# GpSimd takes over half of a group's one-hot tiles in a graph kernel, and their ring grows from four groups to seven

## The chip, the cores and the metric

One core of one Trainium2 chip. The time is the device time of one execution in microseconds (us), the median of three runs. TensorE is the matrix engine (PE in the profile, PEld its weight loads), VectorE is DVE, ScalarE is ACT, GpSimd is POOL, and SyncE (SP) only issues DMAs.

## The reference

The input is a graph of 3125 nodes with 256 features and 50,000 edges that are sorted by their destination. Four blocks follow each other, each on a layer norm of `x` and added to `x`: a graph layer with edge features and an MLP, a mixture of 16 experts, a second graph layer that keeps the 32 largest features of a node, and a mixture of 8 experts. The change touches the sums over edges in the two graph layers:

```python
# first graph layer
msg_in = jnp.concatenate([nodes[senders], edges], axis=-1)
agg = jax.ops.segment_sum(msg_in @ W_message, receivers, num_segments=total_nodes)
...
# second graph layer
summed = jax.ops.segment_sum(h_sparse[src], dst, num_segments=n)
```

## The kernel before

The kernel is one program in stages with a barrier of all engines between them: the norm of the input and the tables (to about 36 us of the span), **O0** (the edge sums of the first graph layer, with the MLP of each tile of 128 nodes as soon as the tile's sums are final), routing and experts, a stage that mixes the experts' rows and makes the sparse rows, **O1** (the edge sums of the second graph layer, with what follows per tile), routing and experts again, and the last mix. O0 and O1 are both written by `sums_and_nodes` with the class `Sums`.

The 50,000 edges are cut into 98 groups of 512 (`NG`, four columns of 128 edges, `GC` = 4), taken from the last to the first. As the edges are sorted, the destinations of a group lie in a window of 128 nodes; `base_row` holds the window's start and `rel_tab` every edge's place in it. Per group `o`:

- GpSimd (`gather`, L761) issues four indirect DMAs (L766), one per column, each of which fetches the 128 source rows that `src_tab` names into the ring `G` of eight groups (`GR`). Ahead of the first it waits until the group eight back is summed (L764).
- In O0, SyncE loads the group's edge features into the ring `EA` of four (`load_edges`).
- VectorE (`hot`, L785) compares a row of the numbers 0 to 127 (`iota_w`) with `rel_tab` and so makes four one-hot tiles of 128x128 in a single instruction of 128x512 (L790), in the ring `OH` of four groups (`HR`). It does so two groups ahead: `add` of group `o` begins with `hot` of group `o + 2`.
- TensorE (`products`, L770) waits for the one-hot tiles, the edge features, the four gathers and a free bank of PSUM, and multiplies: eight products of 128x128 over the gathered rows and, in O0, four over the edge features (L781). Then `summed` is raised.
- VectorE (`add`, L795) adds the bank to the window of `sumT` (L802) and raises `added`.

The queue of GpSimd in these stages holds nothing but the gathers: a loop over all groups (L852). The queues of TensorE, VectorE and ScalarE interleave three or four groups per step with the steps of the node tiles, in an order written out by hand (`NodeMlp`, `NeighbourMeans`). Tiles that `Sums` holds are named with O0 or O1 in the profile: `O0G`, `O0OH`, `O0ps_sums`. The stage that mixes the experts' rows between O0 and O1 has the names `m0...`; there GpSimd has gathers (L1549) and elementwise work (L1569, L1571, L1608, L1612) in one queue.

Of the kernel before, what the change touches and what calls it, by code (L numbers as in the profile page):

```python
# [7 lines left out]
P = 128  # L8
# [3 lines left out]
ALU = mybir.AluOpType  # L12
# [5 lines left out]
GC = 4  # L18
GU = 7
GR = 8  # L20
HR = 4
ER = 4
BU = 4
FAR = 1.0e6
# [2 lines left out]
def build(nc, a, out):  # L27
# [8 lines left out]
    NG = -(-E_N // GE)  # L36
# [43 lines left out]
    with ExitStack() as ctx:  # L80
        def sb(name, shape, dt=F32, c=ctx):
            return c.enter_context(nc.sbuf_tensor(name, shape, dt))

        def pb(name, shape, c=ctx):
            return c.enter_context(nc.psum_tensor(name, shape, F32))
# [3 lines left out]
        def sem(name):  # L89

            step_sems.append(nc.alloc_semaphore(name=name))
            return step_sems[-1]

        def held_sem(name):

            return ctx.enter_context(nc.semaphore(name))
# [22 lines left out]
        iota_w = sb("iota_w", [P, P])  # L119
# [3 lines left out]
        rel_tab = sb("rel_tab", [P, NG + 1, GC])  # L123
# [271 lines left out]
        def segment_sums(tag, rows_dram, with_edges):  # L395

            halves = 3 if with_edges else 2
            with ExitStack() as c:
# [114 lines left out]
                @block.tensor  # L513
                def _(pe):
                    with when(pe, mixed_flag):
                        if with_edges:
                            pe.wait_ge(ones_set, 1)

                        def body(i, first):
                            for s in range(GU):  # L520
                                pe.wait_ge(hot_ready, i * GU + s + 1)
                                if with_edges:
                                    pe.wait_ge(edges_in[s], (i + 1) * 16)
                                pe.wait_ge(gathered[s], (i + 1) * 16 * GC)
                                if not first:
                                    pe.wait_ge(added, i * GU + s + 1 - GU)
                                products(pe, s).then_inc(summed, 1)

                        in_loops(pe, body)

                        def wide(g):
                            if with_edges:
                                pe.wait_ge(w_edge, (g + 1) * 16)
                            hold(pe, "pe", w_gath, (g + 1) * 16 * GC)

                        def window(g, w, n):
                            pe.wait_ge(w_hot, n)
                            products(pe, 0).then_inc(w_sum, 1)

                    wide_groups(pe, wide, window)  # L540

                @block.vector
                def _(dve):
                    with when(dve, mixed_flag):
# [12 lines left out]
                        def body(i, first):  # L557
                            for s in range(GU):

                                if not (first and s < GU - 1):  # L560
                                    dve.wait_ge(summed, i * GU + s + 2 - GU)
                                hot(i * GU + s + 1, (s + 1) % GU).then_inc(hot_ready, 1)
                                base = dve.value_load(base_row[0:1, ds(i * GU + s, 1)], min_val=0, max_val=NPAD)
                                dve.wait_ge(summed, i * GU + s + 1)
                                if not (first and s == 0):
                                    dve.wait_ge(added, i * GU + s)
                                add(base, s).then_inc(added, 1)

                        hot(0, 0).then_inc(hot_ready, 1)
                        if with_edges:  # L570
                            nc.vector.memset(EA[:, :, :, DE:P], 1.0).then_inc(ones_set, 1)
# [89 lines left out]
        class Stores:  # L661


            def __init__(self, tag):
                self.free = [sem(f"{tag}slot_stored{u}") for u in range(TU)]
# [70 lines left out]
        class Sums:  # L736

            def __init__(self, tag, c, rows_dram, with_edges):  # L740
                self.rows_dram, self.with_edges, self.halves = rows_dram, with_edges, 3 if with_edges else 2
                self.G = sb(tag + "G", [P, GR, GC, D], F32, c)
                self.EA = sb(tag + "EA", [P, ER, GC, P], F32, c) if with_edges else None
                self.OH = sb(tag + "OH", [P, HR, GC, P], F32, c)
                self.ps = [pb(f"{tag}ps_sums{b}", [P, 512], c) for b in range(2)]
                self.gathered = [held_sem(f"{tag}gathered{s}") for s in range(GR)]
                self.edges_in = [sem(f"{tag}edges_in{s}") for s in range(ER)]
                self.hot_ready, self.summed, self.added, self.ones_set = (
                    sem(tag + n) for n in ("hot_ready", "summed", "added", "ones_set"))

            def load_edges(self, sp, o):
                g, s = NG - 1 - o, o % ER
# [8 lines left out]
            def gather(self, pool, o):  # L761
                g, s = NG - 1 - o, o % GR
                if o >= GR:
                    pool.wait_ge(self.summed, o + 1 - GR)  # L764
                for k in range(GC):
                    pool.indirect_dma_start(out=self.G[:, s, k, :], out_offset=None, in_=self.rows_dram,  # L766
                                            in_offset=bass.IndirectOffsetOnAxis(ap=src_tab[:, g, k:k + 1], axis=0)
                                            ).then_inc(self.gathered[s], 16)

            def products(self, pe, o):  # L770
                r, h, e = o % GR, o % HR, o % ER
                pe.wait_ge(self.hot_ready, o + 1)
                if self.with_edges:
                    pe.wait_ge(self.edges_in[e], (o // ER + 1) * 16)
                pe.wait_ge(self.gathered[r], (o // GR + 1) * 16 * GC)
                if o >= 2:
                    pe.wait_ge(self.added, o - 1)
                for half in range(self.halves):
                    for k in range(GC):
                        rows = self.EA[:, e, k, :] if half == 2 else self.G[:, r, k, half * P:(half + 1) * P]  # L780
                        last = nc.tensor.matmul(self.ps[o % 2][:, half * P:(half + 1) * P], rows, self.OH[:, h, k, :],  # L781
                                                start=(k == 0), stop=(k == GC - 1))
                last.then_inc(self.summed, 1)

            def hot(self, dve, o):  # L785
                if o >= NG:
                    return
                if o >= HR:
                    dve.wait_ge(self.summed, o + 1 - HR)
                nc.vector.tensor_tensor(  # L790
                    self.OH[:, o % HR, :, :], iota_w[:].unsqueeze(1).to_broadcast([P, GC, P]),
                    rel_tab[:, NG - 1 - o, :].unsqueeze(2).to_broadcast([P, GC, P]),
                    ALU.is_equal).then_inc(self.hot_ready, 1)

            def add(self, dve, o):  # L795
# [1141 lines left out]
```

## Time and profile before

| | |
|---|---|
| median of three runs | 1857.59 us (1856.8 to 1863.58) |
| profiled execution | 1858.26 us |
| span of its profile | 1856.5 us |
| mean granted TensorE clock | 0.826 |
| busy share of the span | TensorE 67%, VectorE 41%, ScalarE 21%, GpSimd 59% |
| gathers of O0, first to last start | 36.4 to 539.8 us |
| gathers of O1, first to last start | 1087.2 to 1585.1 us |

The profiled execution is one of the program's executions on the chip; the span runs from its first to its last instruction. A line such as L766 is a line of the kernel. In a group of instructions, `x392` is their number, then follow their busy time, the mean of one in ns, and the engine's idle time ahead of them with what ended it; "issue" is idle time in which the engine waited for nothing that the profile shows. The granted clock is a share of TensorE's full speed.

### The profile page before, as it was taken

The page shows a single profiled execution, that of the slowest core. Times are in us where ns is not written, and L with a number is a line of the kernel's source. Part 1 is how long each engine was busy: PE and PEld are TensorE (multiplying, and loading weights), DVE is VectorE, ACT ScalarE, POOL GpSimd, SP SyncE. Part 2 cuts the span into 40 slices and gives each one's busy share as a digit, 9 for nine tenths or more (in the row PEclk, how much of TensorE's full clock was granted, in tenths as well). Part 3 has the DMA queues.
Part 4 walks back from the last instruction along what each step waited for, and adds up shares of the span by engine and source line. Part 5 has one row for each costly group of instructions (what it writes and reads, how often), then busy time and mean ns, then how long its engine had stood idle before and what let it go on. Part 6 is the DMA issues. An engine that isn't in the chain of part 4 may idle for free. (4 is left out here: it accounts for less than half of the span.)

```text
span 1856.5 us, 29312 instructions
## 1 busy us (share of the span) xinstructions
PE 1245.4 (67%) x7947; PEld 1107.8 (60%) x7948; DVE 754.6 (41%) x2238; ACT 399.1 (21%) x1320; POOL 1097.3 (59%) x1166
## 2 busy tenths in 40 slices
PE   1778888888873399999455535566556666369920
PEld 1777888888762289999322225565555555259910
DVE  5235555555543601111299932222232222364434
ACT  3011122122101034444344400000000000015533
POOL 4777777777740132222587647777777777134456
PEclk9899999999985799999765667778887777579965
DMA  7444444444430199999322143333333333114455
GB/s 224 131 131 128 131 137 136 133 139 137 134 97 9 53 343 353 350 352 346 106 83 79 59 159 105 108 113 109 112 113 108 113 111 108 30 54 131 129 144 161
DMA packets 204098, 264.53 MB, mean 142 GB/s; under 512 B 75202, under 2 KB 155092, under 8 KB 203722
## 3 DMA queue, kind: packets, MB, share of 16 engines
q0 software_dynamic: 48192, 131.35, 24.6%
q1 hardware_dynamic: 152850, 129.13, 21.3%
q10 hardware_dynamic: 2936, 2.59, 0.6%
q8 instruction: 58, 0.95, 0.2%
q14 instruction: 62, 0.51, 0.1%
HBM read 231.24 MB, written 32.04 MB: 142 GB/s over the span
## 5 line engine op out<-in xcount | busy, mean ns | idle before, releaser
L766 POOL DMA_INDIRECT O0G<-n_rows,src_tab x392 | 385.3, 983 | 140.9 <-issue 129.4
L766 POOL DMA_INDIRECT O1G<-sparse_rows,src_tab x392 | 379.8, 969 | 131.2 <-issue 125.7
L781 PE MATMUL O1ps_sums<-O1OH,O1G 128*128 128x128 f32 x1568 | 280.9, 353 | 211.7 <-issue 142.8
L781 PEld LDWEIGHTS O1ps_sums<-O1OH,O1G 128*128 128x128 f32 x1568 | 260.8, 260 | 231.7 <-issue 186.7
L781 PE MATMUL O0ps_sums<-O0OH,O0G 128*128 128x128 f32 x1568 | 213.2, 293 | 90.4 <-DMA O0G<-n_rows,src_tab 78.0
L781 PEld LDWEIGHTS O0ps_sums<-O0OH,O0G 128*128 128x128 f32 x1568 | 198.7, 206 | 102.9 <-issue 78.1
L802 DVE TENSOR_TENSOR sumT<-sumT,O1ps_sums 128x256 f32 x98 | 41.3, 422 | 372.8 <-PE O1ps_sums L781 372.8
L1388 POOL DMA_INDIRECT e0xs<-token_rows,e0idx x64 | 60.5, 946 | 206.2 <-ACT e0idx L1457 204.8
L802 DVE TENSOR_TENSOR sumT<-sumT,O0ps_sums 128x384 f32 x98 | 54.2, 553 | 240.9 <-PE O0ps_sums L781 240.9
L1414 PE MATMUL e0ps_h<-e0xT,e0W 128*128 128x128 f32 x1024 | 127.6, 279 | 2.3 <-DMA e0W<-in_L_ffn_w 2.3
L1669 PE MATMUL m0ps_d<-w_dense,m0nT 128*128 128x512 f32 x100 | 84.4, 993 | 59.9 <-ACT m0nT L1642 59.9
L1414 PEld LDWEIGHTS e0ps_h<-e0xT,e0W 128*128 128x128 f32 x1024 | 122.2, 196 | 2.6 <-DMA e0W<-in_L_ffn_w 2.5
L1428 PE MATMUL e0ps_y<-e0W,e0hidT 128*128 128x256 f32 x512 | 121.2, 380 | 0.0
L1509 DVE TENSOR_TENSOR e0ys<-e0ps_y,e0b_rows 128x256 f32<-128x256 f32 x64 | 27.2, 424 | 228.1 <-PE e0ps_y L1428 228.1
L781 PE MATMUL O0ps_sums<-O0OH,O0EA 128*128 128x128 f32 x784 | 109.9, 286 | 0.0
L1388 POOL DMA_INDIRECT e1xs<-token_rows,e1idx x56 | 55.4, 989 | 91.9 <-ACT e1idx L1457 90.2
L781 PEld LDWEIGHTS O0ps_sums<-O0OH,O0EA 128*128 128x128 f32 x784 | 102.4, 204 | 0.0
L1428 PEld LDWEIGHTS e0ps_y<-e0W,e0hidT 128*128 128x128 f32 x512 | 92.8, 191 | 10.0
L1471 ACT ACTIVATE e0hidT<-e0ps_h,b_cols 128x128 f32<-128x128 f32 x256 | 73.0, 368 | 94.9 <-PE e0ps_h L1414 94.9
L987 PE MATMUL O0ps<-O0hT,w_mlp 128*128 128x128 f32 x600 | 83.6, 286 | 5.2 <-ACT O0hT L960 3.1
L1763 ACT ACTIVATE O1lhs<-sumT 128x256 f32<-128x256 f32 x25 | 10.3, 416 | 337.3 <-DVE sumT L802 337.3
L987 PEld LDWEIGHTS O0ps<-O0hT,w_mlp 128*128 128x128 f32 x600 | 77.0, 201 | 6.6 <-ACT O0hT L960 3.9
(301 smaller groups left out, 1938.6 us busy)
## 6 DMA issues: line engine op xcount, KB each, us to landing
e0W<-in_L_ffn_w SPq DMA_DIRECT2D x128, 512.0 KB, 5.8
O0EA<-in_edge_attr SPq DMA_DIRECT2D x97, 128.0 KB, 2.6
expert_out<-e0ys SPq DMA_DIRECT2D x64, 128.0 KB, 5.2
expert_out<-e1ys SPq DMA_DIRECT2D x56, 128.0 KB, 1.9
O0G<-n_rows,src_tab POOLq DMA_INDIRECT x392, 2.8
O1G<-sparse_rows,src_tab POOLq DMA_INDIRECT x392, 2.7
e1W_all<-in_L_ffn_w SPq DMA_DIRECT2D x16, 256.0 KB, 6.5
n_rows<-NR SPq DMA_DIRECT2D x5, 640.0 KB, 3.8
```

Of the source, the lines that this page charges most:

```text
L766: pool.indirect_dma_start(out=self.G[:, s, k, :], out_offset=None, in_=self.rows_dram, in_offset=bass.IndirectOffsetOnAxis(ap=src_tab[:, g ...
L781: last = nc.tensor.matmul(self.ps[o % 2][:, half * P:(half + 1) * P], rows, self.OH[:, h, k, :], start=(k == 0), stop=(k == GC - 1))
L802: nc.vector.tensor_tensor(window, window, self.ps[o % 2][:, 0:self.halves * P].rearrange("p (h w) -> p h w", h=self.halves), ALU.add).then ...
L987: last = nc.tensor.matmul(ps_l[:, m * P:(m + 1) * P], w_mlp[:, l, k, m * P:(m + 1) * P], hT[:, s, k, :], start=(k == 0), stop=(k == K2 - 1))
L1388: pool.indirect_dma_start(out=xs[:, s, :], out_offset=None, in_=token_dram, in_offset=bass.IndirectOffsetOnAxis(ap=idx[:, s:s + 1], axis=0 ...
L1414: last = nc.tensor.matmul(ps_h[:, s % 2, j * P:(j + 1) * P], W1[:, s, k, j * P:(j + 1) * P], xT[:, s, k, :], start=(k == 0), stop=(k == K2 ...
L1428: last = nc.tensor.matmul(ps_y[:, s % 2, 0:D], hidT[:, s, j, :], rows, start=(j == 0), stop=(j == FJ - 1))
L1471: last = nc.scalar.activation(hidT[:, s, j, :], ps_h[:, s % 2, j * P:(j + 1) * P], func, bias=b1_cols[:, ds(e * FJ + j, 1)])
L1509: nc.vector.tensor_tensor(ys[:, s, :], ps_y[:, s % 2, 0:D], tile_of(b2_rows, e), ALU.add).then_inc(y_ready, 1)
L1669: last = nc.tensor.matmul(ps_d[:], nT[:, s, k, :], w_dense[:, k, :], start=(k == 0), stop=(k == K2 - 1))
L1763: nc.scalar.activation(self.lhs[:, s, :, :], sumT[:, 0:K2, ds(node_tile(t) * P, P)], ACT.Copy).then_inc(S["lhs_ready"], 1)
```

## The change

GpSimd makes the one-hot tiles of the columns 2 and 3 of each group: behind its third gather of a group, and again behind the fourth, it issues a `tensor_scalar` with `is_equal`, 128x128, that compares `iota_w` with one column of `rel_tab`. Ahead of the first of the two, from the eighth group on, it waits until the group seven back is summed. The second raises a new semaphore, `late_hot_ready`, for which TensorE waits as well. VectorE's comparison covers the columns 0 and 1 alone (128x256). The ring `OH` has seven groups. Both stages are changed, as both use `Sums`.

```diff
-HR = 4
+HR = 7
...
-                self.hot_ready, self.summed, self.added, self.ones_set = (
-                    sem(tag + n) for n in ("hot_ready", "summed", "added", "ones_set"))
+                self.hot_ready, self.late_hot_ready, self.summed, self.added, self.ones_set = (
+                    sem(tag + n) for n in ("hot_ready", "late_hot_ready", "summed", "added", "ones_set"))
...
                     pool.indirect_dma_start(out=self.G[:, s, k, :], out_offset=None, in_=self.rows_dram,
                                             in_offset=bass.IndirectOffsetOnAxis(ap=src_tab[:, g, k:k + 1], axis=0)
                                             ).then_inc(self.gathered[s], 16)
+                    if k == GC // 2 and o >= HR:
+                        pool.wait_ge(self.summed, o + 1 - HR)
+                    if k >= GC // 2:
+                        last = nc.gpsimd.tensor_scalar(self.OH[:, o % HR, k, :], iota_w[:], rel_tab[:, g, k:k + 1], None, ALU.is_equal)
+                last.then_inc(self.late_hot_ready, 1)
 
             def products(self, pe, o):
                 r, h, e = o % GR, o % HR, o % ER
                 pe.wait_ge(self.hot_ready, o + 1)
+                pe.wait_ge(self.late_hot_ready, o + 1)
...
                 nc.vector.tensor_tensor(
-                    self.OH[:, o % HR, :, :], iota_w[:].unsqueeze(1).to_broadcast([P, GC, P]),
-                    rel_tab[:, NG - 1 - o, :].unsqueeze(2).to_broadcast([P, GC, P]),
+                    self.OH[:, o % HR, 0:GC // 2, :], iota_w[:].unsqueeze(1).to_broadcast([P, GC // 2, P]),
+                    rel_tab[:, NG - 1 - o, 0:GC // 2].unsqueeze(2).to_broadcast([P, GC // 2, P]),
                     ALU.is_equal).then_inc(self.hot_ready, 1)
```

## Rows read from the trace of the kernel before

**Rows 1.** The page: GpSimd's busy tenths in 40 slices of the span.
```profile
POOL 4777777777740132222587647777777777134456
```

**Rows 2.** The gathers' line L766: ns min/median/max, and landings.
```profile
L766 POOL DMA_INDIRECT O0G<-n_rows,src_tab x392: 942/946/2035, 36.4 to 539.8; - x196
...
DMA to landing us min/median/max: 2.6/2.7/9.2
```

**Rows 3.** Groups of instructions on GpSimd, the two costliest.
```profile
L766 POOL DMA_INDIRECT O0G<-n_rows,src_tab x392 | 385.3, 983 | 140.9 <-issue 129.4 <-PE O0ps_sums L781 11.6
L766 POOL DMA_INDIRECT O1G<-sparse_rows,src_tab x392 | 379.8, 969 | 131.2 <-issue 125.7 <-PE O1ps_sums L781 5.5
```

**Rows 4.** Timeline: first and last gather of O0 and O1 (start, us, what).
```profile
36.43 2.04 POOL L766 DMA_INDIRECT O0G<-n_rows,src_tab  x1 [21.87 <-issue]
...
539.82 0.95 POOL L766 DMA_INDIRECT O0G<-n_rows,src_tab  x1 [0.30 <-issue]
...
1087.20 1.24 POOL L766 DMA_INDIRECT O1G<-sparse_rows,src_tab  x1 [12.10 <-issue]
...
1585.11 0.95 POOL L766 DMA_INDIRECT O1G<-sparse_rows,src_tab  x1 [0.30 <-issue]
```

**Rows 5.** Waits from 137 to 440 us: total us, times, longest us.
```profile
POOL O0G L766 <- PE O0ps_sums L781: 8.5, 28, 0.3
```

**Rows 6.** Waits from 1100 to 1580 us.
```profile
PE O1ps_sums L781 <- DVE O1OH L790: 41.8, 29, 2.1
...
POOL O1G L766 <- PE O1ps_sums L781: 5.5, 18, 0.3
```

**Rows 7.** Windows: length, busy us (instructions) PE, PEld, DVE, ACT, POOL; clock, DMA.
```profile
36.00:137.00 101.00, 72.40 (x503) 69.45 (x504) 28.64 (x60) 5.91 (x17) 76.53 (x80) 0.92 0.51 133
...
238.00:339.00 101.00, 87.77 (x701) 83.61 (x700) 55.51 (x165) 19.47 (x61) 77.33 (x78) 0.97 0.49 135
...
1190.00:1290.00 100.00, 64.46 (x368) 60.51 (x368) 28.23 (x75) 5.89 (x18) 76.18 (x79) 0.76 0.39 112
```

**Rows 8.** Timeline: VectorE's last addition of each stage.
```profile
545.87 0.55 DVE L802 TENSOR_TENSOR sumT<-sumT,O0ps_sums 128x384 f32 x1 [1.60 <-PE O0ps_sums L781]
...
1590.74 0.42 DVE L802 TENSOR_TENSOR sumT<-sumT,O1ps_sums 128x256 f32 x1 [2.76 <-PE O1ps_sums L781]
```

**Rows 9.** Timeline of GpSimd at the start: copies (CAST) and tensor_scalars.
```profile
4.97 0.28 POOL L257 CAST iota_w<-iota_i 128x128 f32<-128x128 int32 x1
5.20 0.20 POOL L258 CAST win_off<-offi 128x25 f32<-128x25 int32 x1
5.37 0.32 POOL L259 TENSOR_SCALAR row<-rowid 128x25 f32<-128x25 int32 x1
5.75 0.33 POOL L260 TENSOR_SCALAR row_far<-rowid 128x25 f32<-128x25 int32 x1
```

**Rows 10.** Timeline of GpSimd in the mixing stage.
```profile
932.73 1.00 POOL L1549 DMA_INDIRECT m0Y<-expert_out,m0gidx  x1 [0.30 <-issue]
933.75 0.74 POOL L1569 TENSOR_TENSOR m0H<-m0Y,m0own 128x256 f32<-128x256 f32 x1
...
936.02 0.91 POOL L1612 TENSOR_TENSOR m0XB<-X,ln_rows 128x256 f32<-128x256 f32 x1
937.15 1.02 POOL L1549 DMA_INDIRECT m0Y<-expert_out,m0gidx  x1 [0.23 <-issue]
```

**Rows 11.** Groups of instructions on VectorE: the comparison, another of 128x256.
```profile
L790 DVE TENSOR_TENSOR O1OH<-iota_w,rel_tab 128x512 f32<-128x512 f32 x98 | 66.2, 677 | 4.6 <-PEq L102 3.8
...
L1056 DVE TENSOR_TENSOR O0hT<-O0hT,O0yT 128x256 f32<-128x256 f32 x50 | 20.8, 415 | 10.4 <-ACT O0yT L948 10.4
```

**Rows 12.** Timeline of O1: a comparison and the gather that starts inside it.
```profile
1316.95 0.69 DVE L790 TENSOR_TENSOR O1OH<-iota_w,rel_tab 128x512 f32<-128x512 f32 x1
1317.13 1.33 POOL L766 DMA_INDIRECT O1G<-sparse_rows,src_tab  x1 [0.30 <-issue]
```

## The prediction

> **What bounds the kernel now.** I read the page's busy slices first, then the costliest groups of GpSimd, then its timeline inside the two long stages. The slices show two plateaus of GpSimd at 7 tenths [rows 1]; these are the stages O0 and O1, in which it gathers the source rows of 98 groups with four indirect DMAs each, 392 per stage. Seventy-odd per cent busy looks as if a quarter of the engine were free. It is not. A gather takes 946 ns in the median [rows 2], and between two of them stands a pause of 0.30 us. Take O0: the groups' idle time of 140.9 us [rows 3] less the 21.87 us ahead of the first gather [rows 4] is 119.0 us over 391 pauses, 0.304 us each. O1: 131.2 less 12.10 is 119.1 us, again 0.305 us each [rows 3, 4]. So the pause is a fixed part of an indirect DMA, and no idle time is left over. In O0 the first gather starts at 36.43 and the last ends at 539.82 + 0.95 = 540.77: 504.3 us, 5.15 us a group; in O1 from 1087.20 to 1586.06: 498.9 us, 5.09 us a group [rows 4].
>
> Two entries seem to say the contrary, GpSimd waiting for TensorE's sums 28 times in the middle of O0 and 18 times in O1 [rows 5, 6]. Their longest wait is 0.3 us, which is the pause: a sum merely fell into it. GpSimd never waits for a free slot of its ring, so TensorE keeps up with it. TensorE is close in O0 (87.8 us busy of 101) and far off in O1 (64.5 of 100) [rows 7]. Behind the last gather VectorE's last addition starts 5.1 us later in O0 (545.87) and 4.7 us later in O1 (1590.74) [rows 4, 8]: no backlog is worked off there. Both stages therefore last as long as GpSimd's queue plus a fixed tail, and whatever is added to that queue is added to the kernel, one for one.
>
> **What the change adds.** Per group, two tensor_scalar instructions of 128x128 stand in GpSimd's queue, one behind the third gather and one behind the fourth: 196 per stage, 392 in all. Behind each of them wait the next gather and so the group's landing and TensorE's products.
>
> No such instruction is in the trace. Its duration from the nearest rows: a tensor_scalar of 128x25 takes 0.32 us; a plain copy takes 0.20 us at 128x25 and 0.28 us at 128x128, so the 103 more columns cost 0.08 us [rows 9]. Together 0.40 us. The rows differ from the new instruction in reading integers and in taking a constant, not a column of rel_tab; I put nothing on for that.
>
> What it adds to the queue is not its duration, because it may use a part of the pause. The stage between the experts shows GpSimd mixing gathers and arithmetic: a gather that starts at 932.73 and takes 1.00 us is followed at 933.75, after 0.02 us, by an elementwise instruction; an elementwise one that ends at 936.02 + 0.91 = 936.93 is followed at 937.15, after 0.22 us, by a gather [rows 10]. So arithmetic does start in the pause, but a gather behind it still has most of its own pause to make. Added per instruction: 0.02 + 0.40 + 0.22 - 0.30 = 0.34 us. Sum: 392 x 0.34 = 133 us.
>
> The bounds. From below: the instruction vanishes in the pause, 0 us. The 0.22 us speak against it, since several microseconds of arithmetic stood ahead of that gather and its pause was still not prepared. From above: it costs as much as a two-input instruction of double its size, 0.74 us [rows 10], so 0.02 + 0.74 + 0.22 - 0.30 = 0.68 us, 267 us in all. I take 0.34 because the row of the same operation is nearest, and half of the size and one input fewer speak for less than 0.74.
>
> The Trainium skill's Perfetto Trace Analysis (GPSIMD Engine Instruction) advises to time such instructions by the spacing of their starts, as their spans in a profile are unreliable. By spacing, the tensor_scalar of 128x25 costs 5.75 - 5.37 = 0.38 us [rows 9], with the 0.08 us 0.46 us, and from gather start to gather start 0.97 + 0.46 - 1.25 = 0.18 us would be added, 71 us in all. The row that is nearest to the mixed queue speaks for the higher value: from the elementwise start at 936.02 to the gather at 937.15 are 1.13 us, 0.22 us more than its span.
>
> **What it removes.** VectorE's comparison shrinks from 128x512 (677 ns) to 128x256, which by another two-input instruction of that shape takes 415 ns [rows 11]. VectorE is 55.5 of 101 us busy in O0 and 28.2 of 100 in O1 [rows 7] and waits for TensorE, so this saves nothing of its own. It has one effect on GpSimd's queue. In O1 a comparison runs from 1316.95 to 1317.64; the gather that starts inside it at 1317.13 takes 1.33 us and not 0.95 [rows 12]. Such hits are why the gathers' mean lies above their median: (983 - 946) x 392 = 14.5 us in O0, of which the first gather's 2.04 us are 1.1, and (969 - 946) x 392 = 9.0 us in O1 [rows 2, 3, 4]. A gather loses what is left of the comparison less some 0.13 us (1317.64 - 1317.13 = 0.51 us were left and 0.38 us were lost). Chance and loss both go with the length less 0.13 us, so a 415 ns comparison costs (0.285/0.547) squared = 0.27 of it. If in both stages the comparison caused 9 us, 13 us come back. Against that, 392 new instructions are exposed to the same hits; at the gathers' former mean of 0.037 and 0.023 us they lose at most 12 us. I book both at zero and keep -13 and +12 us as ends.
>
> **What I cost at nothing, and its cover.** TensorE gets one more wait per group. The late tiles of a group are ready some 0.4 us behind its last gather's issue, while its rows land 2.7 us behind [rows 2], so the rows still come last; that cover goes only if an instruction took over 2 us. GpSimd's new wait, ahead of the first new instruction of a group, asks for the sums of seven groups back, half a group earlier than the old test for eight groups back would (the third gather stands half way). Behind it stand the rest of the gathers. As no test ever cost more than the pause, and TensorE's busy share falls from 87% to 87.8/114 = 77% in O0 when 101 us become 101 x (5.15 + 0.68)/5.15 = 114 us, it should stay open. If TensorE fell seven groups behind, each such wait would stand bare in the queue. The longer ring is only what lets GpSimd write its half ahead; VectorE, which makes its tiles two groups ahead, never needed it. TensorE's granted clock was 0.92 in the first window of O0, with 72.4 us busy of 101, 0.97 with 87.8, and 0.76 with 64.5 of 100 in O1 [rows 7]; at 0.92 the work of O0 is 87.8 x 0.97/0.92 = 92.6 us of 114, still covered.
>
> **Sum.** The profiled execution took 1858.26 us (span 1856.5 us), 0.67 us over the median of 1857.59 us. 1858.3 + 133 = 1991 us, and the same against the median to within a microsecond. I predict 1991 us. A measurement of this kernel can tell about 0.5%, 9 us, from no change.
>
> **The rivals.**
> - *Cheap instruction*: it adds 0.14 to 0.25 us, as if two starts in a row lay only 0.38 + 0.08 us apart [rows 9] and the gather came as soon (0.02 + 0.95 + 0.46 - 1.25 = 0.18), or as if it took the plain copy's 0.28 us with 0.22 us behind (0.22). 55 to 98 us: 1913 to 1956 us. For it: part of the pause is usable. Against: the nearest row of its kind is 0.12 us above the copy at equal size. 20%.
> - *Dear instruction*: reading its scalar column or comparing costs more, 0.45 to 0.65 us added, 176 to 255 us: 2034 to 2113 us. For it: no row shows a scalar taken from a tile. 18%.
> - *Locked instruction*: it reads SBUF for its whole length, and most of them meet VectorE. Elementwise instructions of GpSimd took 0.74 and 0.91 us in one and the same stage [rows 10]; 0.17 us on each of 392 is 67 us more: 2058 us. Against: VectorE is idle for almost half of O0 and most of O1. 5%. The Trainium skill's SBUF — State Buffer (Who interferes with whom) has this as an exclusive lock between a VectorE instruction with two SBUF inputs and a GpSimd one that reads, the second waiting out the first. By that the trace agrees: the gather at 1317.13 ended 0.82 us behind the comparison, its full length less 0.13 us.
> - *TensorE falls behind*: less busy, it gets the lower clock in O0 too and closes the ring of seven. At O1's 0.76 its work would be 87.8 x 0.97/0.76 = 112 of 114 us, so it only just becomes the bound; with tails some 20 us, 2011 us. 2%.
> - *No change*: all of it fits into the pause; it needs an instruction below 0.30 us and a gather that starts at once behind it. 3%, 1858 us.
> - *Faster*: in O1 TensorE waits 41.8 us for VectorE's comparison [rows 6]. If that paced the stage, half-size comparisons would give up to it back, 1816 us. This decides only where GpSimd is ahead of TensorE by more than the pause, and it never is. 2%.
>
> **Numbers.** The forecast's case (0.25 to 0.45 us added, 1956 to 2034 us) has 50%. From 1925 to 2090 us I leave out the cheapest quarter of the cheap case, the dearest of the dear, no change and faster, under two in ten. Slower by over 0.5%: 50 + 20 + 18 + 5 + 2 = 95%; within: 3%; faster: 2%.
>
> **What the next profile would show.** Gathers still of 946 ns; between the third and the fourth gather of a group, and between the fourth and the next first, a tensor_scalar of about 0.40 us that starts at once behind a gather, with about 0.22 us behind it; a group period of 5.8 us in both stages; O0 and O1 each about 67 us longer and all else as it was; gathers' mean nearer to 946 ns in O1; TensorE waiting more for landings, VectorE's comparison near 415 ns. Wrong would be: waits of GpSimd for sums above 0.3 us (the ring closes), or a pause that shrinks with the instruction inside it (cheap), or an instruction far from 0.40 us.

## The result and the profile after

The changed kernel takes 2093.03 us (median of eight runs, 2090.71 to 2096.95) against 1858.34 us: 1.1261 times as long, 95% interval 1.1247 to 1.1276. I had forecast 1991 us with a range up to 2090 us: the right direction and too small, 133 us against 235. The profiled execution has a span of 2086.6 us, 230.1 us more than before.

GpSimd's two costliest groups and the two new ones, from the page of the changed kernel (they answer to [rows 3]):

```profile
L767 POOL DMA_INDIRECT O0G<-n_rows,src_tab x392 | 393.3, 1003 | 115.1 <-issue 114.8
L767 POOL DMA_INDIRECT O1G<-sparse_rows,src_tab x392 | 390.3, 996 | 103.2 <-issue 103.2
...
L773 POOL TENSOR_SCALAR O1OH<-iota_w,rel_tab 128x128 f32<-128x128 f32 x196 | 127.8, 652 | 6.6
L773 POOL TENSOR_SCALAR O0OH<-iota_w,rel_tab 128x128 f32<-128x128 f32 x196 | 126.6, 646 | 6.5
```

The new instructions' line by itself (duration in ns, minimum, median, maximum):

```profile
L773 POOL TENSOR_SCALAR O0OH<-iota_w,rel_tab x196: 620/626/1116, 40.8 to 655.5; 128x128 f32<-128x128 f32 x196
L773 POOL TENSOR_SCALAR O1OH<-iota_w,rel_tab x196: 620/626/928, 1202.6 to 1816.3; 128x128 f32<-128x128 f32 x196
```

A tensor_scalar takes 626 ns, not the 400 that I had put together; its minimum of 620 lies so near that this is its length when nothing disturbs it. The queue from one group's third gather to the next one's, from GpSimd's timeline in O0 (start, us; answers to [rows 4, 10]):

```profile
304.49 0.96 POOL L767 DMA_INDIRECT O0G<-n_rows,src_tab  x1 [0.31 <-issue]
305.48 0.62 POOL L773 TENSOR_SCALAR O0OH<-iota_w,rel_tab 128x128 f32<-128x128 f32 x1
306.27 1.03 POOL L767 DMA_INDIRECT O0G<-n_rows,src_tab  x1 [0.17 <-issue]
307.33 0.64 POOL L773 TENSOR_SCALAR O0OH<-iota_w,rel_tab 128x128 f32<-128x128 f32 x1
308.14 1.03 POOL L767 DMA_INDIRECT O0G<-n_rows,src_tab  x1 [0.17 <-issue]
309.48 0.95 POOL L767 DMA_INDIRECT O0G<-n_rows,src_tab  x1 [0.30 <-issue]
310.73 0.95 POOL L767 DMA_INDIRECT O0G<-n_rows,src_tab  x1 [0.30 <-issue]
```

A group now takes 310.73 - 304.49 = 6.24 us where an undisturbed one took 5.00 (four times 0.95 + 0.30). Each tensor_scalar follows its gather at once, as forecast. Behind it the pause is 0.17 us and the gather 1.03 us long, together 1.20, where a gather behind a gather has 0.30 + 0.95 = 1.25. So of the pause almost nothing is won: 0.03 + 0.63 + 1.20 - 1.25 = 0.61 us are added per instruction. 392 x 0.61 = 239 us.

First and last work of GpSimd in each stage, and VectorE's last addition, from the timeline (answers to [rows 4, 8]):

```profile
36.48 1.78 POOL L767 DMA_INDIRECT O0G<-n_rows,src_tab  x1 [21.91 <-issue]
...
655.47 0.63 POOL L773 TENSOR_SCALAR O0OH<-iota_w,rel_tab 128x128 f32<-128x128 f32 x1
660.53 0.55 DVE L809 TENSOR_TENSOR sumT<-sumT,O0ps_sums 128x384 f32 x1 [2.49 <-PE O0ps_sums L788]
...
1199.03 1.01 POOL L767 DMA_INDIRECT O1G<-sparse_rows,src_tab  x1 [10.01 <-issue]
...
1816.30 0.64 POOL L773 TENSOR_SCALAR O1OH<-iota_w,rel_tab 128x128 f32<-128x128 f32 x1
1821.38 0.42 DVE L809 TENSOR_TENSOR sumT<-sumT,O1ps_sums 128x256 f32 x1 [4.92 <-PE O1ps_sums L788]
```

GpSimd's queue lasts 656.10 - 36.48 = 619.6 us in O0 (504.3 before) and 1816.94 - 1199.03 = 617.9 us in O1 (498.9): 115.3 and 119.0 us more, 234.3 in all. The tails behind it are 4.4 us each, no longer than before. That is the whole of the lost time: all else together is 4 us shorter in the profiled execution.

The waits in O0 from 150 to 500 us, and the only waits of GpSimd for sums in the whole profile (answer to [rows 5, 6]):

```profile
PE O0ps_sums L788 <- DMA O0G<-n_rows,src_tab: 69.3, 38, 3.5
```
```profile
POOL O0G L767 <- PE O0ps_sums L788: 0.4, 2, 0.2
```

TensorE waits for landings in the main, and GpSimd's two waits for sums, 0.2 us at most, are shorter than its pause: the ring never closes.

### The profile page after: what moved, and what is told of

It is laid out like the page before. It is cut to its first block and busy times, and to the rows that moved or that the text cites. A ratio compares the mean times of both kernels' runs of the same rounds, so it can differ in the third digit from the quotient of the medians.

```text
span 2086.6 us, 29801 instructions
## 1 busy us (share of the span) xinstructions
PE 1339.7 (64%) x7947; PEld 1192.0 (57%) x7948; DVE 709.0 (34%) x2238; ACT 399.5 (19%) x1320; POOL 1370.0 (66%) x1558
## 5 line engine op out<-in xcount | busy, mean ns | idle before, releaser
L788 PE MATMUL O1ps_sums<-O1OH,O1G 128*128 128x128 f32 x1568 | 333.9, 400 | 270.8 <-DMA O1G<-sparse_rows,src_tab 269.4
L788 PEld LDWEIGHTS O1ps_sums<-O1OH,O1G 128*128 128x128 f32 x1568 | 310.8, 304 | 295.6 <-issue 266.9
L767 POOL DMA_INDIRECT O0G<-n_rows,src_tab x392 | 393.3, 1003 | 115.1 <-issue 114.8
L767 POOL DMA_INDIRECT O1G<-sparse_rows,src_tab x392 | 390.3, 996 | 103.2 <-issue 103.2
L788 PE MATMUL O0ps_sums<-O0OH,O0G 128*128 128x128 f32 x1568 | 235.2, 313 | 169.1 <-DMA O0G<-n_rows,src_tab 158.0
L788 PEld LDWEIGHTS O0ps_sums<-O0OH,O0G 128*128 128x128 f32 x1568 | 217.5, 222 | 185.6 <-issue 124.6
L773 POOL TENSOR_SCALAR O1OH<-iota_w,rel_tab 128x128 f32<-128x128 f32 x196 | 127.8, 652 | 6.6
L773 POOL TENSOR_SCALAR O0OH<-iota_w,rel_tab 128x128 f32<-128x128 f32 x196 | 126.6, 646 | 6.5
L788 PE MATMUL O0ps_sums<-O0OH,O0EA 128*128 128x128 f32 x784 | 120.1, 304 | 0.0
L788 PEld LDWEIGHTS O0ps_sums<-O0OH,O0EA 128*128 128x128 f32 x784 | 113.1, 222 | 0.0
```

The lines of the kernel that those rows point to most:

```text
L773: last = nc.gpsimd.tensor_scalar(self.OH[:, o % HR, k, :], iota_w[:], rel_tab[:, g, k:k + 1], None, ALU.is_equal)
```

## The experiments

**Which part of the instruction is long: kinds1.** GpSimd's two tensor_scalars are replaced by four other kinds, one per column and stage. A memset at the start of each stage, left out here, sets the tiles of columns 2 and 3 to zero.

```diff
...
-                    if k >= GC // 2:
-                        last = nc.gpsimd.tensor_scalar(self.OH[:, o % HR, k, :], iota_w[:], rel_tab[:, g, k:k + 1], None, ALU.is_equal)
+                    to, col = self.OH[:, o % HR, k, :], rel_tab[:, g, k:k + 1]
+                    if k == 2 and self.with_edges:
+                        last = nc.gpsimd.tensor_scalar(to, iota_w[:], 64.0, None, ALU.is_equal)
+                    if k == 3 and self.with_edges:
+                        last = nc.gpsimd.tensor_scalar(to, iota_w[:], col, None, ALU.add)
+                    if k == 2 and not self.with_edges:
+                        last = nc.gpsimd.tensor_scalar(to, iota_w[:], 64.0, None, ALU.add)
+                    if k == 3 and not self.with_edges:
+                        last = nc.gpsimd.tensor_scalar(to[:, 0:P // 2], iota_w[:, 0:P // 2], col, None, ALU.is_equal)
...
```

> The changed kernel with other instructions on GpSimd in place of its two tensor_scalars, one kind per column and stage, so its sums are not those of the reference: in O0 column 2 is_equal with a constant, column 3 an add with the column of rel_tab; in O1 column 2 an add with a constant, column 3 is_equal with the column of rel_tab over 64 of 128 columns. All else is as in the changed kernel, where is_equal with the column of rel_tab over 128 columns took 0.62 us undisturbed. If the scalar that comes from a tile costs the extra 0.22 us: constant is_equal 0.40 us, constant add 0.40, add with a tile's column 0.62. If the comparison costs it: constant is_equal 0.62, both adds 0.40. If each column costs more than the copies showed (0.32 us at 25 columns, so 2.9 ns a column): all three of 128 columns 0.62 us, and the one of 64 columns 0.43. With the first two the one of 64 columns takes 0.57 us.

The four lines by themselves (ns, minimum, median, maximum; L775 the constant comparison, L777 the add of a tile's column, L779 the constant add, L781 the comparison over 64 columns):

```profile
L775 POOL TENSOR_SCALAR O0OH<-iota_w x98: 567/572/704, 41.4 to 650.8; 128x128 f32<-128x128 f32 x98
L777 POOL TENSOR_SCALAR O0OH<-iota_w,rel_tab x98: 628/630/1124, 43.3 to 652.6; 128x128 f32<-128x128 f32 x98
L779 POOL TENSOR_SCALAR O1OH<-iota_w x98: 556/558/574, 1198.0 to 1784.4; 128x128 f32<-128x128 f32 x98
L781 POOL TENSOR_SCALAR O1OH<-iota_w,rel_tab x98: 470/476/752, 1199.8 to 1786.2; 128x64 f32<-128x64 f32 x98
```

The plainest of all, the add of a constant, still takes 558 ns. The comparison adds 572 - 558 = 14 ns. A scalar out of a tile adds 626 - 572 = 54 ns to the comparison and 630 - 558 = 72 ns to the add. 64 columns fewer save 626 - 476 = 150 ns, 2.3 ns a column. So of the 0.23 us that I had missed, the columns are most, the scalar's source a minor part, the comparison nearly none. No expectation came alone: the third, by the columns, is nearest, but it had 0.43 us for 64 columns and 0.62 us for all three long ones. The kernel took 2058 us in a single run.

**The same from the short end: kinds2.** The edit is in the same place, with the same memset.

```diff
...
+                    if k == 2 and self.with_edges:
+                        last = nc.gpsimd.tensor_copy(to, iota_w[:])
+                    if k == 3 and self.with_edges:
+                        last = nc.gpsimd.tensor_scalar(to[:, 0:25], iota_w[:, 0:25], 64.0, None, ALU.add)
+                    if k == 2 and not self.with_edges:
+                        last = nc.gpsimd.tensor_scalar(to[:, 0:25], iota_w[:, 0:25], col, None, ALU.is_equal)
+                    if k == 3 and not self.with_edges:
+                        last = nc.gpsimd.tensor_scalar(to[:, 0:28], src_tab[:, 0:7, :].rearrange("p a c -> p (a c)"), 64.0, None, ALU.add)
...
```

> As before with four more kinds, and again sums that are not those of the reference: in O0 column 2 a plain copy of 128x128 floats, column 3 an add of a constant over 25 columns; in O1 column 2 is_equal with a tile's column over 25 columns, column 3 an add of a constant over 28 columns of integers. The copy: 0.28 us if the copy of integers at the start was a fair row for it. The add of a constant over 25 columns: 0.32 us if reading floats costs what reading integers cost in the row that I leaned on, 0.2 us if the integers made that row long. is_equal with a tile's column over 25 columns: 0.54 us if a fixed cost (scalar or comparison) makes the instruction long, 0.32 us if the columns do. The integers: 0.32 us by the row of before.

Its four lines, in the same columns:

```profile
L775 POOL COPY O0OH<-iota_w x98: 294/298/430, 41.5 to 583.2; 128x128 f32<-128x128 f32 x98
L777 POOL TENSOR_SCALAR O0OH<-iota_w x98: 305/307/574, 43.0 to 584.7; 128x25 f32<-128x25 f32 x98
L779 POOL TENSOR_SCALAR O1OH<-iota_w,rel_tab x98: 377/381/393, 1133.8 to 1686.9; 128x25 f32<-128x25 f32 x98
L781 POOL TENSOR_SCALAR O1OH<-src_tab x98: 313/317/572, 1135.5 to 1688.5; 128x28 f32<-128x28 int32 x98
```

The row of before that I started from was fair: 307 ns on floats, 317 on integers, 0.32 there [rows 9]. The copy was fair as a copy, 298 ns. What was not fair is to take the copy's price of a column for a tensor_scalar. The add of a constant goes from 307 ns at 25 columns to 558 at 128: 251 ns for 103 columns, 2.4 ns each, three times the copy's 0.8 [rows 9]. With a tile's scalar it goes from 381 to 626, 2.4 ns each again; its 381 ns lie nearer to the 0.32 us expected if the columns make the length than to the 0.54 of a fixed cost. With these shorter instructions the kernel took 1963 us in a single run.

**Is the loss linear in the instructions: quarter and three.** GpSimd makes one column's tile, or three, instead of two; VectorE makes the rest. The edit of quarter; three has 1 in place of 3.

```diff
...
-                    if k == GC // 2 and o >= HR:
+                    if k == 3 and o >= HR:
...
-                    if k >= GC // 2:
+                    if k >= 3:
...
-                    self.OH[:, o % HR, 0:GC // 2, :], iota_w[:].unsqueeze(1).to_broadcast([P, GC // 2, P]),
...
+                    self.OH[:, o % HR, 0:3, :], iota_w[:].unsqueeze(1).to_broadcast([P, 3, P]),
...
```

> The changed kernel with GpSimd making the tile of column 3 alone, VectorE three of four: 196 tensor_scalars in place of 392. My theory: GpSimd's queue paces O0 and O1 and every instruction in it costs its 0.61 us from end to end: 196 x 0.61 = 120 us, less some 3 us that gathers lose less to a shorter comparison: 1975 us. Rival: part of the 235 us comes from TensorE, whose granted clock fell in both stages; then the first half of the instructions costs less than the second: below 1960 us.

> The changed kernel with GpSimd making the tiles of columns 1, 2 and 3, VectorE one of four: 588 tensor_scalars. My theory: 588 x 0.61 = 360 us, less some 10 us of gathers' losses: 2208 us, as far above the changed kernel as the latter is above the one of a quarter. Rival, as before: TensorE's clock and the ring begin to cost, more than 2220 us, with waits of GpSimd for sums above the pause.

One column: 1978.73 us, 1.0653 (1.0618 to 1.0689). Two: 1.1261. Three: 2204.2 us, 1.1857 (1.1822 to 1.1892). In the kernel's time these are 121, 234 and 345 us over 1857: 121, 113 and 111 us for each further column, 0.57 to 0.62 us an instruction. By the rival the first would have cost least. It measured highest, by about as much as the intervals leave open, so the loss is linear within the noise, and no cost of the ring or of TensorE's clock shows. In the profile with three columns GpSimd's waits for sums are still below the pause:

```profile
POOL O0G L767 <- PE O0ps_sums L788: 1.2, 7, 0.2
```

**The place in the queue: both_last.**

```diff
-                    if k >= GC // 2:
-                        last = nc.gpsimd.tensor_scalar(self.OH[:, o % HR, k, :], iota_w[:], rel_tab[:, g, k:k + 1], None, ALU.is_equal)
+                    if k == GC - 1:
+                        for c in range(GC // 2, GC):
+                            last = nc.gpsimd.tensor_scalar(self.OH[:, o % HR, c, :], iota_w[:], rel_tab[:, g, c:c + 1], None, ALU.is_equal)
```

> The changed kernel with both tensor_scalars behind the fourth gather of a group. My theory: GpSimd's queue pays for the length of every instruction in it, so the place changes nothing: 2093 us within 0.5%. Rival: being interrupted has a price of its own (a gather behind a tensor_scalar takes 1.03 us and not 0.95), and one interruption per group in place of two saves 0.08 us x 196 = 16 us: 2077 us.

2083.06 us, 1.1210 (1.1186 to 1.1234): about 10 us below the changed kernel, and its interval does not touch that of the changed kernel (1.1247 to 1.1276). So the place does change a little; the time lies between the two expectations. The timeline in O0 shows two instructions merged into one line, with the gather behind them:

```profile
299.41 1.21 POOL L774 TENSOR_SCALAR O0OH<-iota_w,rel_tab 128x128 f32<-128x128 f32 x2
300.79 1.03 POOL L767 DMA_INDIRECT O0G<-n_rows,src_tab  x1 [0.17 <-issue]
302.13 0.95 POOL L767 DMA_INDIRECT O0G<-n_rows,src_tab  x1 [0.30 <-issue]
```

Two take 1.21 us, less than twice 0.626: the second starts before the first has ended, and it has no gap behind a gather. Per group that saves 2 x (0.03 + 0.63) - (0.03 + 1.21) = 0.08 us. Against it, one gather more per group follows a gather, at 1.25 us in place of 1.20. The 0.03 us that are left make 6 us over 196 groups, over half of the 10; the rest is not explained here. The rival's reason is not borne out: a gather behind arithmetic still takes 1.03 us, but starts 0.13 us earlier, so it was never dearer.

**The ring: ring4 and ring7_alone.** The changed kernel with the ring of four, and the kernel before with the ring of seven.

```diff
-HR = 7
+HR = 4
```

> The changed kernel with the ring of four groups of one-hot tiles. My theory: TensorE keeps within four groups of GpSimd nearly always, as it waits for landings: 2093 us within 0.5%, waits of GpSimd for sums not above the pause. Rival: the ring of seven is needed, as TensorE takes three or four groups in a burst between the steps of the node tiles; then GpSimd waits for sums in O0 above all, 10 to 50 us more: 2103 to 2143 us.

2093.07 us, 1.1251 (1.1225 to 1.1277). In the whole profile GpSimd waits four times for a sum, again for less than the pause:

```profile
POOL O0G L767 <- PE O0ps_sums L788: 0.7, 4, 0.2
```

Four groups would have done.

> The kernel before with nothing but the ring of seven groups of one-hot tiles. My theory: VectorE makes its tiles two groups ahead whatever the ring, so nothing moves: 1858 us within 0.3%. Rival: the larger ring moves other tiles in SBUF or lets VectorE run further ahead, and moves the time by over 0.5%.

1858.19 us, 1.0008 (0.9997 to 1.0018). Nothing, as expected.

**What VectorE's comparison does to GpSimd: half_dve and one_input.** The first keeps VectorE's half-size comparison and the ring of seven and drops GpSimd's share, so half of the edges are left out of the sums. The second is the kernel before with four one-tensor comparisons on VectorE.

```diff
-HR = 4
+HR = 7
...
-                    self.OH[:, o % HR, :, :], iota_w[:].unsqueeze(1).to_broadcast([P, GC, P]),
...
+                    self.OH[:, o % HR, 0:GC // 2, :], iota_w[:].unsqueeze(1).to_broadcast([P, GC // 2, P]),
...
+                        nc.vector.memset(sums.OH[:, :, GC // 2:GC, :], 0.0)
```

> The changed kernel without GpSimd's share: VectorE compares columns 0 and 1 alone, the tiles of columns 2 and 3 are zeros from the start of the stage, so half of the edges are left out of the sums. It is what the change takes off VectorE, by itself. If the half-size comparison gives back what the full one takes from gathers that start inside it (gathers' end-to-end means lay 33 and 22 ns above their median, 13 and 8.5 us in all): gathers' means near 960 and 950 ns and 10 to 14 us less, 1845 us. If that loss has another cause: 1858 us. If TensorE's waits for VectorE's comparison paced O1: 1816 us.

```diff
-                nc.vector.tensor_tensor(
-                    self.OH[:, o % HR, :, :], iota_w[:].unsqueeze(1).to_broadcast([P, GC, P]),
-                    rel_tab[:, NG - 1 - o, :].unsqueeze(2).to_broadcast([P, GC, P]),
-                    ALU.is_equal).then_inc(self.hot_ready, 1)
+                for k in range(GC):
+                    last = nc.vector.tensor_scalar(self.OH[:, o % HR, k, :], iota_w[:], rel_tab[:, NG - 1 - o, k:k + 1], None, ALU.is_equal)
+                last.then_inc(self.hot_ready, 1)
```

> The kernel before with VectorE's comparison of two tensors (128x512, both in SBUF) replaced by four tensor_scalars of 128x128 that read one tensor and a scalar column. If it is the second SBUF input that makes a gather wait, the comparisons no longer touch GpSimd: O1's gathers all at 946 ns, O0's lose only to VectorE's other instructions with two SBUF inputs, 12 to 17 us less: 1843 us. If any comparison of VectorE disturbs gathers, or the longer time on VectorE (four of some 0.25 us against 0.68) tells: 1858 us or more.

half_dve: 1840.05 us, 0.9905 (0.9892 to 0.9918), 5 us below the first expectation; its gathers' means are 956 and 953 ns:

```profile
L766 POOL DMA_INDIRECT O0G<-n_rows,src_tab x392 | 374.9, 956 | 141.0 <-issue 127.3 <-PE O0ps_sums L781 13.7
L766 POOL DMA_INDIRECT O1G<-sparse_rows,src_tab x392 | 373.5, 953 | 132.1 <-issue 128.2 <-PE O1ps_sums L781 4.0
```

one_input: 1842.46 us, 0.9916 (0.9903 to 0.9929). The groups of GpSimd in one_input, and those of VectorE's comparison:

```profile
L766 POOL DMA_INDIRECT O0G<-n_rows,src_tab x392 | 375.3, 957 | 141.0 <-issue 130.4 <-PE O0ps_sums L781 10.7
L766 POOL DMA_INDIRECT O1G<-sparse_rows,src_tab x392 | 372.4, 950 | 129.7 <-issue 126.6 <-PE O1ps_sums L781 3.0
```
```profile
L791 DVE TENSOR_SCALAR O0OH<-iota_w,rel_tab 128x128 f32<-128x128 f32 x392 | 87.3, 303 | 0.0
L791 DVE TENSOR_SCALAR O1OH<-iota_w,rel_tab 128x128 f32<-128x128 f32 x392 | 86.7, 300 | 4.6 <-PEq L102 3.8
```

In O1 VectorE is busy 86.7 us with the comparison instead of 66.2 [rows 11], and yet the kernel is 15 us faster: the gathers' means fall from 983 and 969 ns [rows 3] to 957 and 950, (26 + 19) x 392 = 18 us. The time is the one expected, but not for the reason expected: a comparison of a single tensor holds gathers as well. From one_input's timeline in O1, one of the four comparisons with the gather that starts inside it, and one of VectorE's additions with another gather:

```profile
1264.83 0.28 DVE L791 TENSOR_SCALAR O1OH<-iota_w,rel_tab 128x128 f32<-128x128 f32 x1
1264.91 1.01 POOL L766 DMA_INDIRECT O1G<-sparse_rows,src_tab  x1 [0.30 <-issue]
...
1302.58 0.42 DVE L801 TENSOR_TENSOR sumT<-sumT,O1ps_sums 128x256 f32 x1 [2.11 <-PE O1ps_sums L781]
1302.65 0.94 POOL L766 DMA_INDIRECT O1G<-sparse_rows,src_tab  x1 [0.30 <-issue]
```

The first gather ends at 1265.92, 0.81 us behind the comparison's end at 1265.11; in the kernel before it was 0.82 us behind the two-tensor comparison [rows 12]. Of the 74 gathers of both stages that start with more than 0.15 us of a one-tensor comparison left, 44 end 0.81 to 0.83 us behind it; nearly all the others keep their 0.95 us. The addition, which reads one of its tensors from PSUM, holds no gather (0.94 us). So it is not the second tensor in SBUF. What differs is the length: a gather waits at most for the rest of one instruction of 0.28 us, where the two-tensor comparison lasts 0.68 us. one_input is faster than both kernels.

## Why the prediction was wrong, point by point

- *GpSimd's queue paces O0 and O1, one for one*: right. GpSimd's queues in the two stages grew by 115.3 and 119.0 us, the kernel by 235, and a third column adds as much as the second.
- *The instruction's length, 0.40 us*: this is the step that failed. It took 626 ns. I had taken 0.08 us for 103 columns from two copies; on the same engine a tensor_scalar pays 0.25 us for them (kinds1, kinds2). The scalar from a tile, on which I put nothing, costs another 0.05 to 0.07 us, the comparison 0.01.
- *What the pause gives back, 0.06 us*: mis-sized as well. By the timeline it is 0.63 - 0.61 = 0.02 us: the added time is nearly the instruction's length. The pause behind the instruction is even shorter than I had it, 0.17 us and not 0.22, but the gather itself takes 1.03 us in place of 0.95, which I had left out. The row that I used hinted at it: the gather at 937.15 took 1.02 us, the one at 932.73 1.00 [rows 10].
- The sum with the measured terms: 0.61 in place of 0.34 us, 239 instead of 133. Less the 8 us of the next point this is 231, against 234 us by which the two queues grew.
- *VectorE's hits on gathers, zero with -13 and +12 us as ends*: held, within its ends. Over all instructions of the two traces, the excess from end to end over the medians was 13 and 8.5 us before and 7.5 and 6.5 us after, gathers and tensor_scalars together: 8 us came back. The half-size comparison alone is worth 17 us (half_dve; I had put it at 13), so by difference the new instructions gave up some 9 us again (I had at most 12).
- *The waits that I cost at nothing*: held. No wait of GpSimd for a sum reached the pause, and none of TensorE's waits in the profile ends with a tile of GpSimd's.
- *The rivals*: the dear instruction (0.45 to 0.65 us added, 2034 to 2113 us, 18%) is what came, but mostly by the columns; the reasons that I gave it, the scalar column and the comparing, account for 0.06 to 0.08 us. The cheap one fell: two starts in a row 0.38 us apart told nothing of a mixed queue. (The advice of the Trainium skill's Perfetto Trace Analysis, GPSIMD Engine Instruction, to time by such spacings would have given 71 us, with the same price of a column; here the spans together with their pauses came nearer, and the measurement decides.) The lock exists and did not decide: of the 626 ns none are due to it, and means of 646 and 652 show 20 to 26 ns an instruction. TensorE's granted clock did fall, to 0.93 in the window of O0 in which it had been 0.97 and to 0.69 in one of O1 against 0.76 [rows 7], and no cost of it shows: TensorE still waits for landings. No change and faster fell with the measured time.

The Trainium skill's SBUF — State Buffer (Who interferes with whom) has the lock; this trace shows it in both directions. From the changed kernel's timeline in O1:

```profile
1512.76 0.39 DVE L797 TENSOR_TENSOR O1OH<-iota_w,rel_tab 128x256 f32<-128x256 f32 x1
1512.94 0.69 POOL L773 TENSOR_SCALAR O1OH<-iota_w,rel_tab 128x128 f32<-128x128 f32 x1
```
```profile
L797 DVE TENSOR_TENSOR O0OH<-iota_w,rel_tab x98: 361/416/673, 36.8 to 647.2; 128x256 f32<-128x256 f32 x98
```

The tensor_scalar that starts inside the comparison ends at 1513.63, 0.48 us behind the comparison's end, and takes 0.69 us and not 0.63. The other way round, a comparison that starts inside a tensor_scalar takes 0.56 us and ends 0.04 us behind it:

```profile
1456.28 0.62 POOL L773 TENSOR_SCALAR O1OH<-iota_w,rel_tab 128x128 f32<-128x128 f32 x1
...
1456.38 0.56 DVE L797 TENSOR_TENSOR O1OH<-iota_w,rel_tab 128x256 f32<-128x256 f32 x1
```

The longest comparison of O0, 673 ns, starts inside a gather; but most that start inside GpSimd's work keep about their median of 416 ns.

The pause has a small share in the miss: of the 0.27 us by which an instruction's price was too low, 0.23 us are its length and 0.04 us the pause of 0.30 us behind each gather, of which I had taken 0.06 us for room. Almost none of it is.

## What to carry to other kernels

Before work is moved to an engine, look whether its queue paces the stage: equal pauses that no wait explains belong to the instructions and are no free time. A duration may be scaled by size only along rows of the same operation; on GpSimd a column cost 0.8 ns in a copy and 2.4 ns in a tensor_scalar, a factor of three that a row of the right operation at one size can't show. And where GpSimd issues gathers back to back, several short VectorE instructions may be better than one long one, even if together they take longer: a gather that is held waits only for the one that it starts in.

## What the runs showed of the hardware that I had not expected

- On GpSimd a tensor_scalar of floats takes about 0.25 us plus 2.4 ns a column (307 ns at 25, 558 ns at 128), with a scalar from a tile 0.05 to 0.07 us more; a copy of 128x128 takes 298 ns.
- A gather behind arithmetic ends 1.20 us behind it, one behind a gather 1.25 us, so interleaving is nearly free of a price and of a gain. Two tensor_scalars in a row overlap a little (1.21 us for both).
- An indirect gather that starts inside a VectorE comparison of two tensors in SBUF ends 0.82 us behind it, and most that start inside a tensor_scalar of a single tensor, with more than 0.15 us of it left, do the same (0.81 us in one_input); VectorE's additions out of PSUM hold none. Replacing one comparison of 0.68 us per group by four of 0.28 us took 0.84% off the kernel (ratio 0.9916, 0.9903 to 0.9929).
